# Seven sums of absolute weights moved from the gate and up part into the output projection of an attention and FFN layer

**Profiler page.** How to read it: one execution, slowest core, us unless ns; L and a number is a source line. 1 busy time by engine, 2 the same in 40 slices (tenths; PEclk the granted TensorE clock), 3 DMA queues, 4 the chain that set the end, 5 groups by cost and what they waited for, 6 DMA issues and landing times.

```text
span 2329.3 us, 30731 instructions; the slowest of 8 cores (2310.2 to 2329.3 us)
## 1 busy us (share of the span) xinstructions
PE 2163.5 (93%) x10489; PEld 1012.8 (43%) x10648; DVE 1199.6 (52%) x1677; ACT 1268.4 (54%) x1340; POOL 77.2 (3%) x140
## 2 busy tenths in 40 slices
PE   4899999999789899999999999999987899999998
PEld 2444445554344344444444444444433344444443
DVE  4664143545556766544444444426677768660026
ACT  4634564434356678877765555546456854750131
POOL 1000000000000010000000000000000000000000
PEclk9999999999999999999999999999998999999999
DMA  8678799978782488998888989865476446822345
GB/s 276 221 231 248 202 243 267 230 179 227 170 226 82 165 298 299 339 337 309 300 302 305 321 309 319 307 221 200 154 236 239 160 136 229 272 77 73 109 163 217
DMA packets 92342, 535.59 MB, mean 230 GB/s; under 512 B 10845, under 2 KB 11101, under 8 KB 37918
## 3 DMA queue, kind: packets, MB, share of 16 engines
q1 hardware_dynamic: 62574, 441.23, 56.1%
q0 software_dynamic: 13488, 63.02, 12.2%
q10 hardware_dynamic: 16128, 29.37, 3.9%
HBM read 529.48 MB, written 37.75 MB: 244 GB/s over the span
## 4 chain that ended last, share of the span: by engine, by line
PE 71%; DVE 12%; issue 7%; ACT 5%; DMA 4%; DVEq 0%; ACTq 0%; SPq 0%; another core or an unknown queue 0%
PE ps L1016 32%; PE ps L1024 15%; PE ps L965 5%; PE ps L797 4%; PE ps L818 4%; PE ps L902 2%; DMA wfb<-wgt 2%; PE ps L763 2%; DVE P L1474 2%; PE ps L738 2%; DVE P L1397 2%; PE ps L688 1%; ACT wfb L1807 1%; DMA wfb<-wut 1%; ACT P L1854 1%
## 5 line engine op out<-in xcount | busy, mean ns | idle before, releaser
L1016 PE MATMUL ps<-xq,tq 128*128 128x512 bf16 x4009 | 894.1, 382 | 20.4 <-DVE P L1564 6.7
L1016 PEld LDWEIGHTS ps<-xq,tq 128*128 128x128 fp8e4 x4096 | 401.9, 98 | 508.8 <-issue 36.7
L1807 ACT ACTIVATE wfb<-wfb,is_col 128x2048 int8<-128x2048 f32 x192 | 381.7, 1995 | 175.4 <-DMA wfb<-wut 94.2
L1608 ACT ACTIVATE wfb<-wfb 128x2048 f32<-128x2048 f32 x173 | 329.3, 1904 | 144.0 <-DMA wfb<-wut 47.9
L1024 PE MATMUL ps<-tq,P 128*128 128x512 fp8e4 x1664 | 368.1, 382 | 12.8 <-ACT P L1818 7.4
L1365 DVE TENSOR_SCALAR tq<-wfb 128x2048 fp8e4<-128x2048 int8 x176 | 214.5, 1220 | 158.3 <-PE ps L1024 89.7
L1024 PEld LDWEIGHTS ps<-tq,P 128*128 128x128 bf16 x1664 | 163.4, 98 | 213.6 <-issue 21.5
L1564 DVE SCALAR_TENSOR_TENSOR P<-ps,s,P 128x512 f16<-128x512 f32 x128 | 96.0, 750 | 251.8 <-PE ps L1016 251.6
L1906 ACT ACTIVATE sig_scr<-P 128x512 f16<-128x512 f16 x128 | 78.5, 623 | 156.7 <-DVE P L1557 148.9
L1557 DVE TENSOR_TENSOR P<-ps,bc_g 128x512 f16<-128x512 f32 x128 | 88.0, 687 | 144.3 <-PE ps L1016 144.3
L965 PE MATMUL ps<-P,hi_t 128*128 128x512 f16 x640 | 146.9, 380 | 12.2 <-ACT P L1847 6.1
(11 more groups left out here) (200 smaller groups left out, 1907.5 us busy)
## 6 DMA issues: line engine op xcount, KB each, us to landing
wfb<-wgt SPq DMA_DIRECT2D x128, 1024.0 KB, 9.1
wfb<-wut SPq DMA_DIRECT2D x128, 1024.0 KB, 9.7
wfb<-wdt SPq DMA_DIRECT2D x128, 1024.0 KB, 6.9
tq<-tern_d ACTq DMA_DIRECT2D x64, 256.0 KB, 2.7
tern_gu<-tq POOLq DMA_DIRECT2D x48, 256.0 KB, 7.5
tq<-tern_gu ACTq DMA_DIRECT2D x48, 256.0 KB, 4.5
xin<-x_pre SPq DMA_DIRECT2D x8, 1024.0 KB, 9.0
wk_f<-wk SPq DMA_DIRECT2D x8, 1024.0 KB, 16.6
```

Of the source, the lines that this page charges most:

```text
L1016: mm = t.matmul(out=ps[k % 4][:, 0:512], lhsT=tq[e.slot][:, j, :], rhs=xq[g][:, j, :], start=(j == 0), stop=(j == 15))
L1608: s.activation(out=w, in_=w, func=AF.Abs, accum_out=scol[:, j.col:j.col + 1]).then_inc(s_wab, 1)
L1807: s.activation(out=w.bitcast(I8T)[:, 0:D], in_=w, func=AF.Copy, scale=is_col[:, m:m + 1]).then_inc(s_wsc, 1)
```

**Old kernel.**

- median of 3 runs: 2330.61 us (2327.65 to 2331.48)
- profiled execution, slowest core: 2329.3 us (cores 2310.2 to 2329.3)
- TensorE busy: 2163.5 us, 93%
- ScalarE busy: 1268.4 us, 54%
- VectorE busy: 1199.6 us, 52%
- DMA, all queues: 535.59 MB, mean 230 GB/s
- sums on ScalarE (L1608): 173 x 1904 ns = 329.3 us
- chain of waits, by engine: PE 71%, DVE 12%, issue 7%, ACT 5%, DMA 4%

**Computes.**

```python
# attention: gated linear attention, 8 heads, chunks of 128
o = silu(x @ Wg + bg) * norm(chunked_gla(q, k, v, gk))
x = x + layernorm(o @ Wo)                      # the output projection

def act_quant(x):
    scale = 127.0 / clip(max(abs(x), axis=-1), EPS)
    return clip(round(x * scale), -128, 127) / scale
def weight_quant(w):
    scale = clip(mean(abs(w)), EPS)            # over the whole weight: the sums
    return clip(round(w / scale), -1, 1) * scale
def h_bitlinear(x, w):
    return act_quant(fwht(x)) @ weight_quant(w).T

gate, up = h_bitlinear(h, w_gate), h_bitlinear(h, w_up)     # w: (8192, 2048)
x = x + layernorm(h_bitlinear(silu(gate) * up, w_down))     # h = layernorm(x)
```

**Modification.** The string that hands out sums to the attention part and the projection gets seven more for ScalarE, so that 99 sums instead of 92 lie ahead of the gate steps and `entry_table` places 93 instead of 100 behind. In the projection ScalarE now takes a sum after each of the steps -32 to -20, where it took one after each odd step; from step -19 on nothing changes. The number of sums in all, their order and the three buffers stay.

```diff
-SUMS_ATT = "av" * 5 + "v" * 14 + "a" * (10 + 8 + 40 + 10)
+SUMS_ATT = "av" * 5 + "v" * 14 + "a" * (10 + 8 + 40 + 17)
@@ in scalar_program, the loop over the projection's steps
         for step in range(WO0, 0):              # WO0 = -32
             ...
             if step == -12:
                 sum_some(1)
             wo_copy(int(step >= WO1), step - (WO1 if step >= WO1 else WO0))
-            if step < -13 and step % 2:
+            if step < -19 or step < -13 and step % 2:
                 sum_some(1)
             beside_last(step)
```

**After the run.** The kernel now needs 1.1% more time.

| | before | after |
|---|---|---|
| median | 2329.74 us | 2356.6 us |
| ratio, 95% interval | | 1.0114 (1.0097 to 1.0131) |
| profiled execution, slowest core | 2329.3 us | 2353.7 us |
| projection, first matmul of it (L902) to first gate matmul (L1016), median of the 8 cores | 149.0 us | 172.6 us |
| first gate matmul to the last down matmul (L1024), median of the 8 cores | 1541.7 us | 1538.9 us |

The kernel became 1.14% slower, 27 us. Medians are of all executions and ratios of the fast ones alone, since in some executions the cores of one die run at a lower granted clock and take some per cent longer.

The account below looks back on a forecast made before the run. In the projection's first half TensorE sets the pace, with the DMA engines nearly full and added sums lacking tiles. Sum: 2330.6 + 13 (lag) - 2 (given back) = 2342 us, range 2328 to 2355.

Parts of the forecast that it names:

- Of 20 us I expect about 13 to reach the end: Projection's first half: of 20 us of delay from late tiles, about 13 us lengthen the kernel.
- The lag of the copies: Projection's first half: sums waiting for tiles hold back PSUM copies; the tenth step's copy moves from 668 to about 690 us.
- three PSUM banks ahead: Projection: TensorE can run three banks, about 11 us, ahead of ScalarE's late copies.
- the 2.80 us wait: Transposes at 677.62 us, before the change: they already wait 2.80 us for what ScalarE's copies feed.
- The 22 us themselves: Projection's first half: seven more MB at about 3 us each are 22 us of transfers, where 3 us were free.
- about 6.5 us apart: Projection's first half: tiles arrive at 665.08, 671.93 and about 679 us, while the change asks for one every 3.6 us.
- the residual's transfer beside them: Projection's first half: a freed slot refills some 17 us later because residual and last weight block come in beside it.
- What was given back: Gates and columns: ScalarE saves 7 x 2.1 = 15 us, but TensorE is nearly full; 1 to 2 us taken off.
- The waits on stored copies: Whole part after the projection: what TensorE still waits for, 4.9 us in five waits.

**Why the prediction had the mechanism and missed the size.**

The kernel took 2356.6 us, 27 us (1.14%) more, where 2342 us with a range up to 2355 was forecast.

**The main cause: ScalarE, which takes its operations in their order, had to wait for the tiles of the added sums, and PSUM copies stood behind those waits.** (These copies take TensorE's results out of its four PSUM banks, and make a bank free again.) In the first half of the projection its waiting for tiles rose from 5.5 to 26.3 us on core 2, the core whose rows are read here (from at most 5.5 to between 22.7 and 27.2 us on the eight cores), and the projection took 172.6 instead of 149.0 us in the median core. With seven operations of the same form on data that was already there, the kernel took 2330.96 us (ratio 1.0007, interval 0.9995 to 1.0019). So the work of 7 x 2.1 us alone cost nothing; it needs the tiles' lateness beside it.

**The step that failed: "Of 20 us I expect about 13 to reach the end".** The lag of the copies was put at 22 us (tenth copy from 668 to about 690 us; it ran at 693.4, 25.4 us late) and then cut down to 13, since TensorE can run three PSUM banks ahead. Measured, 23.6 us reached the first gate matmul in the median core. It did run ahead, and then waited: 12.9 us for copies, and up to 11.4 us (2.8 before) for the transposes' input. In TensorE's own order the first transposes, of the rows that the layer norm has just finished, stand behind the twelfth of the 32 units and need the tenth copy; a lead in banks can't help an instruction that needs the late result itself. The prediction named the 2.80 us wait there, which means no slack, and gave slack all the same. All of it came through on core 2: transposes 25.25 us late, first gate matmul 25.6 us late. The 22 us themselves were also reckoned short: seven tiles of 1.05 MB at the 284 GB/s that were named are 26 us of transfers, and the two stretches had 2 us of DMA time free, not 3.

**Right: what would be short, and why.** Tiles were expected about 6.5 us apart; from the fourth to the seventh sum they came 7.3, 6.6 and 6.5 us apart, and closer behind that (the eighth sum began 3.8 us later, the ninth did not wait). That the residual's transfer beside them was a reason held too: with it issued some 40 us later the changed kernel took 2345.24 us (ratio 1.0062 instead of 1.0114), and 11 or 12 of the 27 us were gone, while the same edit on the kernel before changed nothing (ratio 0.9997). The loads' median from issue to landing fell from 14.7 to 7.7 us by it.

**How work and waiting add up.** On core 2 the added work is 7 x (1.90 + 0.19) = 14.6 us. With the waits it makes 14.6 + 26.3 = 40.9 us after the change, and the projection was 25.1 us longer; 14.6 + 10.4 = 25.0 with the residual later, and 8.7 us longer; 14.6 + 15.2 = 29.8 with the seven loads left out, and 13.9 us longer; 14.6 + 0 with the work alone, and 0.3 us shorter. The differences are 15.8, 16.3, 15.9 and at least 14.6 us. An estimate from this: ScalarE had about 16 us to spare there. The seven sums' work takes nearly all of that, so that each us of waiting beyond it lengthens the kernel. It holds beyond this core: in the kernel after, with the residual later and with the loads left out, on all 24 cores, the projection is longer than 149.0 us by the waiting less 0.4 to 2.3 us. Where the added work met waits of 2.4 to 3.3 us in the run with the work alone (three cores), the projection took at most 1.0 us more. Waiting without the added work cost nothing up to the 5.5 us of the kernel before (149.0 us on core 2, as on cores that did not wait); more of it wasn't tried, so that half is argued. The sum also says why leaving out the loads of the seven sums still cost some 15 us (2344.26 us, ratio 1.0066): buffers freed late kept the remaining loads late, 15.2 us of waits.

**What was given back: at most 3 us.** I had taken off 1 to 2. The part from the first gate matmul to the last down matmul took 1538.9 us in the median core against 1541.7, but with the same later part and the seven sums in the projection's second half it took 1542.7 us, and single cores of the kernel before took 1538.3. So a gain isn't shown. The waits on stored copies, from which I had expected it, stayed at 4.9 us. TensorE was full beside the gates (99.53 of 100 us busy before), so ScalarE work and loads taken away there had nothing to shorten. In the repeated columns the new placing of the remaining sums also cost something: there TensorE waited for VectorE's products (L1564) for 9.7 to 16.8 us on each of the 32 cores of the four runs with 99 sums ahead of the gates, and for 3.5 to 9.1 us on the 24 cores of the three runs with 92. Other waits shrank (on core 2 one for quantized activations went from 6.6 to 0.7 us, and one of 2.9 us for the total of a weight's sums is gone), so the part did not get longer.

**The place was most of it, not all.** With the seven sums in the second half of the projection, and the first transposes on time, the kernel took 2337.26 us (ratio 1.0032, interval 1.0018 to 1.0045): no gain either. There the Hadamard steps wait for ScalarE, which shows for 2.8 of the 6.9 us on core 2; the rest is open.

**What to carry to other kernels.**

An operation put into an idle engine's queue costs two things, its own time and its wait for data, and in an in-order queue both are paid by whatever stands behind it; compare their sum with the engine's idle time in that very stretch, and don't count all of it (here ScalarE was idle for 23.6 of 50 us, and by the estimate about 16 could be filled). Before adding consumers to a stretch, look at its DMA share and at waits that are there already: here waits of 3.4 and 1.6 us for tiles at a share of 0.93 to 0.98 became 26.3 us with seven more tiles. And a lead through spare buffers counts only until the first instruction that needs the late result itself.

**What the hardware showed beyond that.**

In the kernel after, TensorE ran at the lower granted clock for a while after its waits, on core 2: behind the wait of 5.96 us at 667.42 us sixteen matmuls took 6.34 us, and the next sixteen, at 674.75 us, 3.61 us. The granted clock of the stretches from 668 and 693 us was 0.90 and 0.80, against 0.93 and 1.00 before: part of the time at the lower of its two levels, 1.2 GHz, and the rest at 2.4 GHz. That is some 2.7 us on one unit, which the next wait hid: the unit behind it still waited 0.98 us for its copy.

The transfer of 2 MB for the residual was 41.9 us under way beside the other loads before the change and 42.9 us after it, and with it the 1 MB loads took nearly twice as long to land (14.7 against 7.7 us in the median of core 2, 16 to 66 us after the first matmul). The DMA share of these 50 us was 0.99 both with it and with it moved to their last 13 us, yet the traffic rose from 243 to 289 GB/s. The residual and the block of the projection's weights are the transfers of their queue here, and both make bf16 of f32 on the way. The queues of core 2 after the change, from 630 to 700 us (packets, MB, share of the 16 engines' time), the plain loads first:

```profile
q1 hardware_dynamic: 1296, 9.44, 38.8%
q0 software_dynamic: 672, 4.19, 37.7%
```

Per MB that the profile counts, the converting transfers took 2.2 times the DMA time of the plain ones (1.6 to 2.2 times in such stretches of other cores and runs). The 4.19 MB are what they write (two tiles of 2 MB); they read twice as much, and per MB read the two kinds are within a tenth of each other here (4.5 and 4.1% of the stretch). So the f32 bytes that such a load reads are nearer to its price than the bytes that it writes. What takes the time in it was not tried.
